# Two weight products regrouped and two loads moved beside an edge pass, in a graph network kernel

## The chip, the cores and the metric

The kernel runs on one core of a Trainium2 chip. The metric is the device time of one execution in microseconds; a measurement is the median over executions. Engines are named as in the profile: PE (TensorE, matrix products; its weight loads stand apart as PEld), DVE (VectorE), ACT (ScalarE), POOL (GpSimd) and SP (SyncE, which here only starts DMAs).

## The reference, cut to what matters

There are 12,500 nodes with 64 features and 212,500 edges. Four graph layers follow each other, each fed by the rectified layer norm of x and added to x.

```python
h = maximum(layernorm(x), 0);  x = x + relational(h)   # two rounds, 65 edge types, root and residual weights
h = maximum(layernorm(x), 0);  x = x + cosine(h)       # begins with Wh = h @ W + b
h = maximum(layernorm(x), 0);  x = x + attention(h)
h = maximum(layernorm(x), 0);  x = x + propagate(h)    # ends with combined @ W.T + b, combined = (h + h1 + h2) * 0.3
```

A round of the relational layer is `relu(sum over types of mean @ W_r + h @ root + bias) + relu(h @ res_W + res_b)`.

## The kernel before, in words

Nodes lie in SBUF as 98 blocks of 128 (one node a partition), 64 columns each: `h`, `xt`, `acc` and `tab` have all blocks side by side. Everything is float32 except two helper products in bfloat16. The program is a row of blocks; in each block every engine has its own list of instructions with semaphore waits, and a block ends for all engines together. `signals.clear()` between blocks clears the semaphores and adds a barrier of all engines.

The long stretches are edge passes (`edge_pass`): 220 steps of 8 tiles of 128 edges. In each step POOL starts 8 indirect DMAs that gather 128 rows of 256 bytes or a little more (line 262), ACT prepares the indices of the step after next (line 283), DVE makes the 128x128 masks that place edges on nodes (line 390), and weighs the gathered rows (line 421 in the pass of kind `typed_again`), PE multiplies masks by messages (line 363), and DVE adds the sums to `acc` (line 472). Passes that look up something of the edge's own node also transpose masks (line 328) and multiply with them (line 339). Buffers are double: POOL may overwrite the rows of a step two steps later, once they have been weighed.

The relational layer's second round works so. A table of all 67 products of each node's `h` (65 types, the root weight, the residual weight) is written to DRAM as `typed_table`. The pass `typed1` gathers from it. Then SP loads x once more into the new tile `xt` (lines 1701 and 1702), and `relational_end(1, x3)` takes the root and residual products from the table in four pieces of 25 blocks, through two buffers `part` (line 1475), adds biases and `acc`, rectifies (lines 1493 to 1503) and adds to `xt`. Both tiles `xt` and `part` are allocated behind the pass.

`times_weights` is used twice: for the cosine layer (names `cos_...`) and for the output (`prop_...`). A pair of blocks (128 nodes by 2 x 64 columns) is one step; there are 49. ACT copies the pair out of `h` (line 568), PE transposes it into PSUM (line 584), ACT copies the transpose back (line 575), PE multiplies its upper and its lower half by the 64x64 weight, one after the other (line 589), and DVE's `consume` adds a bias or adds 0.3 of the result to `xt` (lines 1718 and 1788). The buffers are double; the first three and last two steps are written out, the rest are loops.

Of the kernel before, what the change touches and what calls it, by code (L numbers as in the profile page):

```python
# [28 lines left out]
P = 128  # L29
D = 64  # L30
# [142 lines left out]


def edge_pass(nc, name, kind, c, rec, f_index, f_local, acc, aw, table=None, tw=0,
              own=None, ow=0, own_row=None, acc_row=None, region_row=None, beside=None):

# [14 lines left out]
    with ExitStack() as ctx:  # L192
# [53 lines left out]
            return found[:, :, 0:(G // 2) * w].rearrange("p h (j w) -> p h j w", w=w)  # L246

        with nc.Block() as block:
            if gathers:
                @block.gpsimd  # L250
                def _(pool):
                    def step(s):

                        pool.wait_ge(staged, s.g + 1)

                        if kind == "plain":
                            wait_positive(pool, summed, s.g - 1)
                        else:
                            wait_positive(pool, weighed, (s.g - 1) * KW)
                        pool.sem_inc(pool_turn, 1)  # L260
                        for j in range(G):
                            pool.indirect_dma_start(  # L262
                                rows[s.slot][:, j, :], None, table,
                                bass.IndirectOffsetOnAxis(ap=index[s.slot][:, j:j + 1], axis=0),
                            ).then_inc(gathered[s.slot], 16)
                    over_steps(pool, NG, step)
            else:
                @block.gpsimd
                def _(pool):
                    beside["pool"](pool)  # L270
# [110 lines left out]
            def _(dve):  # L381
# [92 lines left out]
                def step(s):  # L474
# [6 lines left out]
                    if kind == "attention":  # L481
                        weigh_attention(s)

                dve.memset(acc[:, :], 0.0).then_inc(cleared, 1)
                dve.memset(zeros[:, :], 0.0).then_inc(cleared, 1)
                dve.wait_ge(cleared, 2)
# [54 lines left out]
                                             op0=ALU.max, op1=ALU.mult).then_inc(done, 1)  # L541


def times_weights(nc, name, c, h, w2, f, consume, k):

    pairs = NB // 2  # L550
    with ExitStack() as ctx:
        pair = [ctx.enter_context(nc.sbuf_tensor(f"{name}_pair{s}", [P, P], F32)) for s in range(2)]
        ht = [ctx.enter_context(nc.sbuf_tensor(f"{name}_ht{s}", [P, P], F32)) for s in range(2)]
        tp = [ctx.enter_context(nc.psum_tensor(f"{name}_tp{s}", [P, 512], F32)) for s in range(2)]
        out = [ctx.enter_context(nc.psum_tensor(f"{name}_out{s}", [P, 2, 512], F32)) for s in range(2)]
        names = ["copied", "turned", "turned_out", "product", "used", "copy_turn"]
        copied, turned, turned_out, product, used, copy_turn = (
            signals.new(f"{name}_{n}") for n in names)

        with nc.Block() as block:  # L560
            @block.scalar
            def _(act):
                def copy_in(s):

                    if not s.first():
                        wait_positive(act, turned, s.g - 1)
                        act.sem_inc(copy_turn, 1)
                    nc.scalar.copy(pair[s.slot][:, :], h[:, bass.ds(s.g * P, P)]).then_inc(copied, 1)  # L568

                def step(s):  # L570
                    copy_in(s)
                    act.wait_ge(turned, s.g + 1)

                    wait_positive(act, product, s.g - 1)
                    nc.scalar.copy(ht[s.slot][:, :], tp[s.slot][:, 0:P]).then_inc(turned_out, 1)  # L575
                over_pairs(act, step)

            @block.tensor
            def _(pe):
                def step(s):  # L580
                    pe.wait_ge(copied, s.g + 1)

                    wait_positive(pe, turned_out, s.g - 1)
                    pe.transpose(tp[s.slot][:, 0:P], pair[s.slot][:, :], c["ident"][:, :]).then_inc(turned, 1)  # L584
                    pe.wait_ge(turned_out, s.g + 1)

                    wait_positive(pe, used, (s.g - 1) * k)
                    for j in range(2):
                        mm = pe.matmul(out[s.slot][:, j, 0:f], ht[s.slot][D * j:D * j + D, :], w2[D * j:D * j + D, 0:f],  # L589
                                       start=True, stop=True)  # L590
                    mm.then_inc(product, 1)
                over_pairs(pe, step)

            @block.vector
            def _(dve):
                def step(s):
                    dve.wait_ge(product, s.g + 1)
                    consume(dve, s, out[s.slot][:, :, 0:f], used)
                over_pairs(dve, step)


YW = 7 * D
# [744 lines left out]
def gnn_kernel(nc, x, src, dst, edge_type_65, edge_weight, edge_weight_n2, L0_gnn_W, L0_gnn_root, L0_gnn_bias,  # L1347
# [9 lines left out]
    with ExitStack() as ctx:  # L1357
# [92 lines left out]
        def relational_end(l, x_tile=None, beside=None):  # L1450

            BP = -(-NB // 4)
            pieces = [(k, k % 2, slice(k * BP, min((k + 1) * BP, NB))) for k in range(4)]
            K = 3 if x_tile is None else 4
            with ExitStack() as inner:
                part = [inner.enter_context(nc.sbuf_tensor(f"part{l}_{s}", [P, BP, 2 * D], F32)) for s in range(2)]
                loaded = [signals.new(f"rel{l}_loaded{s}") for s in range(2)]  # L1460
                done, cut = signals.new(f"rel{l}_done"), signals.new(f"rel{l}_cut")
                products = typed_table.rearrange("(b p r) d -> p b (r d)", p=P, r=RT)
                with nc.Block() as block:
                    if beside is not None:
                        @block.gpsimd
# [3 lines left out]
                    @block.sync  # L1469
                    def _(sp):  # L1470
                        for k, s, at in pieces:
                            if k >= 2:

                                sp.wait_ge(done, K * (k - 1))
                            sp.dma_start(part[s][:, 0:at.stop - at.start, :], products[:, at, R * D:RT * D]).then_inc(loaded[s], 16)

                    @block.scalar
                    def _(act):
# [205 lines left out]
                        pool_s(pool)  # L1684
        load_order(nc, "load_b", order_b, rec_b)
        signals.clear()
        edge_pass(nc, "typed1", "typed_again", c, rec_a, 0, 2, acc, D, table=typed_table, tw=D, acc_row=row_a, region_row=tiles_a[64:65, :])
        signals.clear()
        xt = sb("xt", [P, NB * D])
        x3 = xt[:, :].rearrange("p (b d) -> p b d", d=D)  # L1690
        with ExitStack() as inner:
            cleared, loaded = (signals.new(n) for n in ("x_cleared", "x_loaded"))
            with nc.Block() as block:
                @block.vector
                def _(dve):
                    dve.memset(xt[:, (NB - 1) * D:NB * D], 0.0).then_inc(cleared, 1)

                @block.sync
                def _(sp):
                    sp.wait_ge(cleared, 1)  # L1700
                    sp.dma_start(x3[:, 0:NB - 1, :], x[0:(NB - 1) * P, :].rearrange("(b p) d -> p b d", p=P)).then_inc(loaded, 16)
                    sp.dma_start(x3[0:NLAST, NB - 1, :], x[(NB - 1) * P:N, :]).then_inc(loaded, 16)
                    sp.wait_ge(loaded, 32)
        relational_end(1, x3)

        def rows(ap, n):
            return ap.unsqueeze(1).broadcast_to([P, NB, n])
# [5 lines left out]

        normalize(nc, "norm1", x3, h3, acc3)
        with ExitStack() as inner:
            def consume(dve, s, res, used):
                to = tab[:, bass.ds(s.g * (2 * WIDE), 2 * WIDE)].rearrange("p (b w) -> p b w", w=WIDE)[:, :, 0:D]
                dve.tensor_tensor(to, res, rows_of["b_cos"][:, :].unsqueeze(1).broadcast_to([P, 2, D]), ALU.add).then_inc(used, 1)
# [64 lines left out]
            ("v", lambda: v.tensor_tensor(h3, h3, acc3[:, :, 0:D], ALU.add)),  # L1783
        ])

        def consume(dve, s, res, used):
            to = xt[:, bass.ds(s.g * (2 * D), 2 * D)].rearrange("p (b d) -> p b d", d=D)
# [34 lines left out]
```

## Time and profile before

| what | us |
|---|---|
| median of 3 runs | 17106.94 (17105.68 to 17107.61) |
| profiled execution | 17102.71 |
| its span, first to last instruction | 17100.1 |
| busy in the span: PE, DVE, ACT, POOL | 10166.5, 6356.1, 2105.8, 11780.9 |

POOL is busy 69% of the span and PE 59%, nearly all of it in the edge passes. The mean granted clock of PE over the span is 0.555 of 2.4 GHz; the two levels are 1.00 (2.4 GHz) and 0.50 (1.2 GHz). In the profile's rows L12 is line 12 of the kernel, times are microseconds from the span's start, and the text in square brackets is how long the engine had been idle and what ended that.

### The profile page before, as it was taken

The page shows a single profiled execution, that of the slowest core. Times are in us where ns is not written, and L with a number is a line of the kernel's source. Part 1 is how long each engine was busy: PE and PEld are TensorE (multiplying, and loading weights), DVE is VectorE, ACT ScalarE, POOL GpSimd, SP SyncE. Part 2 cuts the span into 40 slices and gives each one's busy share as a digit, 9 for nine tenths or more (in the row PEclk, how much of TensorE's full clock was granted, in tenths as well). Part 3 has the DMA queues.
Part 4 walks back from the last instruction along what each step waited for, and adds up shares of the span by engine and source line. Part 5 has one row for each costly group of instructions (what it writes and reads, how often), then busy time and mean ns, then how long its engine had stood idle before and what let it go on. Part 6 is the DMA issues. An engine that isn't in the chain of part 4 may idle for free. (4 is left out here: it accounts for less than half of the span.)

```text
span 17100.1 us, 187744 instructions
## 1 busy us (share of the span) xinstructions
PE 10166.5 (59%) x47588; PEld 8583.0 (50%) x47589; DVE 6356.1 (37%) x8776; ACT 2105.8 (12%) x4597; POOL 11780.9 (69%) x12590
## 2 busy tenths in 40 slices
PE   6703488888682444437888868888834444344444
PEld 3302388877332333327777758888723333333333
DVE  8887844444202222234444442222231111211111
ACT  5500011111460000011111111111100000000000
POOL 2377777777677777737777757777657777677775
PEclk9855555555795555555555555555555555555555
DMA  8700011111691111121111131111211111111111
GB/s 268 276 2 10 5 26 26 26 26 26 215 314 26 26 26 26 26 41 30 27 27 27 27 27 27 27 27 27 25 30 28 28 28 28 33 28 28 27 28 28
DMA packets 788014, 854.98 MB, mean 50 GB/s; under 512 B 329788, under 2 KB 617212, under 8 KB 787708
## 3 DMA queue, kind: packets, MB, share of 16 engines
q0 software_dynamic: 392288, 368.31, 12.2%
q1 hardware_dynamic: 395676, 486.09, 8.7%
q8 instruction: 21, 0.34, 0.0%
q14 instruction: 29, 0.24, 0.0%
HBM read 395.97 MB, written 457.57 MB: 50 GB/s over the span
## 5 line engine op out<-in xcount | busy, mean ns | idle before, releaser
L262 POOL DMA_INDIRECT prop_rows<-node_table,prop_index x3520 | 3329.1, 946 | 1284.2 <-issue 1084.1
L262 POOL DMA_INDIRECT typed_rows<-typed_table,typed_index x3520 | 3329.2, 946 | 1154.4 <-issue 1122.7
L363 PE MATMUL prop_sums<-prop_rows,prop_mask 128*128 128x64 f32 x7040 | 1615.2, 424 | 2651.7 <-DMA prop_rows<-node_table,prop_index 2651.7
L363 PEld LDWEIGHTS prop_sums<-prop_rows,prop_mask 128*128 128x128 f32 x7040 | 1534.6, 330 | 2907.4 <-issue 2907.4
L363 PE MATMUL typed_sums<-typed_msg,typed_mask 128*128 128x64 f32 x7040 | 1542.2, 410 | 1597.5 <-DVE typed_msg L421 1326.3
L363 PEld LDWEIGHTS typed_sums<-typed_msg,typed_mask 128*128 128x128 f32 x7040 | 1463.6, 317 | 1872.7 <-issue 1872.7
L262 POOL DMA_INDIRECT cosine_rows<-node_table,cosine_index x1760 | 1664.7, 946 | 809.4 <-issue 519.7
L262 POOL DMA_INDIRECT attention_rows<-node_table,attention_index x1760 | 1664.6, 946 | 741.5 <-issue 716.8
L1261 POOL DMA_INDIRECT order_b<-move_b_what,move_b_at x1664 | 1637.1, 984 | 649.9 <-issue 562.5
L390 DVE TENSOR_TENSOR prop_mask<-rec_a,prop_held 128x1024 f32<-128x1024 f32 x440 | 537.1, 1221 | 3617.7 <-PE prop_sums L363 3617.6
L363 PE MATMUL attention_sums<-attention_msg,attention_mask 128*128 128x65 f32 x3520 | 807.6, 421 | 266.6 <-DVE attention_msg L461 266.6
L363 PEld LDWEIGHTS attention_sums<-attention_msg,attention_mask 128*128 128x128 f32 x3520 | 767.3, 330 | 372.5 <-issue 372.5
L363 PEld LDWEIGHTS cosine_sums<-cosine_msg,cosine_mask 128*128 128x128 f32 x3520 | 598.2, 264 | 533.0 <-issue 533.0
L363 PE MATMUL cosine_sums<-cosine_msg,cosine_mask 128*128 128x64 f32 x3520 | 636.5, 356 | 381.7 <-DVE cosine_msg L448 381.7
L390 DVE TENSOR_TENSOR typed_mask<-rec_a,typed_held 128x1024 f32<-128x1024 f32 x440 | 535.6, 1217 | 749.2 <-PE typed_sums L363 749.2
L339 PE MATMUL cosine_found<-tab,cosine_mask_t 128*128 x3520 | 802.1, 419 | 8.5 <-issue 2.3
L339 PE MATMUL typed_found<-tab,typed_mask_t 128*128 x3520 | 786.7, 414 | 5.3 <-issue 1.5
L339 PEld LDWEIGHTS cosine_found<-tab,cosine_mask_t 128*128 128x128 f32 x3520 | 772.4, 332 | 25.6 <-issue 24.7
L339 PEld LDWEIGHTS attention_found<-s_src,attention_mask_t 128*128 128x128 f32 x3520 | 777.2, 333 | 1.1 <-issue 1.1
L339 PE MATMUL attention_found<-s_src,attention_mask_t 128*128 x3520 | 773.2, 350 | 0.8 <-ACT attention_mask_t L296 0.8
L339 PEld LDWEIGHTS typed_found<-tab,typed_mask_t 128*128 128x128 f32 x3520 | 763.3, 328 | 10.9 <-issue 10.7
L719 PE MATMUL y_out<-y_w,y_ht 128*128 128x448 bf16 (+1 forms) x1960 | 684.6, 349 | 63.7 <-ACT y_buf L744 27.0
(308 smaller groups left out, 14163.4 us busy)
## 6 DMA issues: line engine op xcount, KB each, us to landing
typed_table<-y_buf SPq DMA_DIRECT2D x442, 448.0 KB, 3.5
typed_table<-spare SPq DMA_DIRECT2D x440, 448.0 KB, 3.6
typed_rows<-typed_table,typed_index POOLq DMA_INDIRECT x3520, 2.4
prop_rows<-node_table,prop_index POOLq DMA_INDIRECT x3520, 2.4
cosine_rows<-node_table,cosine_index POOLq DMA_INDIRECT x1760, 2.4
attention_rows<-node_table,attention_index POOLq DMA_INDIRECT x1760, 2.4
order_b<-move_b_what,move_b_at POOLq DMA_INDIRECT x1664, 2.1
node_table<-tab SPq DMA_DIRECT2D x8, 1666.0 KB, 15.8
```

The costliest lines, as they stand in the source:

```text
L262: pool.indirect_dma_start(rows[s.slot][:, j, :], None, table, bass.IndirectOffsetOnAxis(ap=index[s.slot][:, j:j + 1], axis=0),).then_inc(g ...
L339: mm = pe.matmul(found[:, j // each, (j % each) * ow:(j % each) * ow + ow], mask_t[:, j, :], own[:, bass.ds(offsets[j], ow)], start=(j % e ...
L363: mm = pe.matmul(sums[s.slot][:, bass.ds(regions[j], aw)], mask[s.slot][:, j, :], what, start=False, stop=(j == G - 1), skip_group_check=True)
L390: dve.tensor_tensor(mask[s.slot][:, :, :], loc, numbers.unsqueeze(1).broadcast_to([P, G, P]), ALU.is_equal).then_inc(masked, 1)
L719: pe.matmul(o, first, w11[:, at], start=True, stop=False)
L1261: pool.indirect_dma_start(table, bass.IndirectOffsetOnAxis(ap=at[s.slot][:, j:j + 1], axis=0), what[s.slot][:, j, :], None).then_inc(moved ...
```

## The change

Two things are changed. First, `times_weights` works in groups of four pairs, 13 groups (the last has one pair), all written out with no loop. PE transposes four pairs straight from `h` into one PSUM bank; ACT copies the bank back in one instruction; the weight stands twice on the diagonal of a 128x128 tile `both` that is zero elsewhere, so that one product of 128 rows by 128 columns does both blocks of a pair; DVE consumes eight blocks at once. PE's order puts the transposes of group q+1 ahead of the products of group q. DVE makes `both` at the beginning.

Second, `xt` is allocated ahead of the second typed pass, and SP loads x and the first two product pieces inside that pass's block (`loads`), after DVE has cleared the last block of `xt` (`clear_first`). The two buffers `part` now lie in `tab`, which this pass does not use. The block that loaded x and one `signals.clear()` are gone; the third and fourth pieces are loaded as before.

```diff
 def edge_pass(nc, name, kind, c, rec, f_index, f_local, acc, aw, table=None, tw=0,
-              own=None, ow=0, own_row=None, acc_row=None, region_row=None, beside=None):
+              own=None, ow=0, own_row=None, acc_row=None, region_row=None, beside=None, loads=None, clear_first=None):
...
         with nc.Block() as block:
+            if loads is not None:
+                @block.sync
+                def _(sp):
+                    loads(sp)
...
+                if clear_first is not None:
+                    clear_first(dve)
                 dve.memset(acc[:, :], 0.0).then_inc(cleared, 1)
...
-def times_weights(nc, name, c, h, w2, f, consume, k):
+def times_weights(nc, name, c, h, w2, consume):
     pairs = NB // 2
+    groups = [(q, q % 2, q * GROUP, min(GROUP, pairs - q * GROUP)) for q in range(-(-pairs // GROUP))]
...
             @block.scalar
             def _(act):
...
+                for q, s, first, n in groups:
+                    act.wait_ge(turned, q + 1)
+                    wait_positive(act, product, q - 1)
+                    nc.scalar.copy(ht[s][:, 0:n * P], tp[s][:, 0:n * P]).then_inc(turned_out, 1)
             @block.tensor
             def _(pe):
...
+                def transposes(q, s, first, n):
+                    wait_positive(pe, turned_out, q - 1)
+                    for k in range(n):
+                        mm = pe.transpose(tp[s][:, k * P:(k + 1) * P], h[:, (first + k) * P:(first + k + 1) * P], c["ident"][:, :])
+                    mm.then_inc(turned, 1)
+                transposes(*groups[0])
+                for q, s, first, n in groups:
+                    if q + 1 < len(groups):
+                        transposes(*groups[q + 1])
+                    if q == 0:
+                        pe.wait_ge(filled, 3)
+                    pe.wait_ge(turned_out, q + 1)
+                    wait_positive(pe, used, q - 1)
+                    for k in range(n):
+                        mm = pe.matmul(out[s][:, k * P:(k + 1) * P], ht[s][:, k * P:(k + 1) * P], both[:, :], start=True, stop=True)
                     mm.then_inc(product, 1)
             @block.vector
             def _(dve):
...
+                dve.memset(both[:, :], 0.0).then_inc(filled, 1)
+                dve.wait_ge(filled, 1)
+                for at in (0, D):
+                    dve.tensor_copy(both[at:at + D, at:at + D], w2[at:at + D, 0:D]).then_inc(filled, 1)
+                for q, s, first, n in groups:
+                    dve.wait_ge(product, q + 1)
+                    consume(dve, slice(2 * first, 2 * (first + n)), out[s][:, 0:n * P].rearrange("p (b w) -> p b w", w=D), used)
...
-        edge_pass(nc, "typed1", "typed_again", c, rec_a, 0, 2, acc, D, table=typed_table, tw=D, acc_row=row_a, region_row=tiles_a[64:65, :])
-        signals.clear()
         xt = sb("xt", [P, NB * D])
...
+            parts = relational_parts(None, 1)
+            def loads(sp):
+                sp.wait_ge(x_cleared, 1)
+                sp.dma_start(x3[:, 0:NB - 1, :], x[0:(NB - 1) * P, :].rearrange("(b p) d -> p b d", p=P)).then_inc(x_loaded, 16)
+                sp.dma_start(x3[0:NLAST, NB - 1, :], x[(NB - 1) * P:N, :]).then_inc(x_loaded, 16)
+                for k, s, at in relational_pieces()[0:2]:
+                    relational_load(sp, k, s, at, *parts)
+                sp.wait_ge(x_loaded, 32)
+            edge_pass(nc, "typed1", "typed_again", c, rec_a, 0, 2, acc, D, table=typed_table, tw=D, acc_row=row_a, region_row=tiles_a[64:65, :],
+                      loads=loads, clear_first=lambda dve: dve.memset(xt[:, (NB - 1) * D:NB * D], 0.0).then_inc(x_cleared, 1))
+            relational_end(1, x3, parts=parts)
...
-            times_weights(nc, "cos", c, h, w_cos, D, consume, 1)
+            times_weights(nc, "cos", c, h, w_cos, consume)
...
-        times_weights(nc, "prop", c, h, w_out, D, consume, 1)
+        times_weights(nc, "prop", c, h, w_out, consume)
```

## Rows read from the trace of the kernel before

**Rows 1.** Page, costliest groups: busy, mean ns of one | idle before, releaser.

```profile
L262 POOL DMA_INDIRECT typed_rows<-typed_table,typed_index x3520 | 3329.2, 946 | 1154.4 <-issue 1122.7
```

**Rows 2.** Timeline behind the second typed pass: start, us, engine, line, operation.

```profile
7503.77 0.69 DVE L472 TENSOR_TENSOR acc<-acc,typed_sums 128x512 f32 x1 [3.44 <-PE typed_sums L363]
...
7523.00 4.88 SPq L1475 DMA_DIRECT2D part<-typed_table  x2
7531.74 3.49 DVE L1493 TENSOR_TENSOR part<-part,biases 128x3200 f32<-128x3200 f32 x1 [26.33 <-DMA part<-typed_table]
```

**Rows 3.** Timeline behind the last edge pass.

```profile
16997.51 6.69 DVE L1782 TENSOR_TENSOR acc<-acc,inv_deg 128x6272 f32<-128x6272 f32 x1 [0.32 <-PEq L248]
```

**Rows 4.** Timeline of the cosine stage: its first copy, and one step.

```profile
7596.67 0.30 ACT L568 COPY cos_pair<-h 128x128 f32<-128x128 f32 x1 [7.89 <-PEq L507]
...
7620.27 0.47 PE L584 MATMUL cos_tp<-ident,cos_pair 128*128 128x128 f32 x1
...
7620.78 0.27 ACT L575 COPY cos_ht<-cos_tp 128x128 f32<-128x128 f32 x1 [0.99 <-PE cos_tp L584]
...
7621.10 0.69 PE L589 MATMUL cos_out<-w_cos,cos_ht 64*128 64x64 f32 x4 [0.35 <-ACT cos_ht L575]
```

**Rows 5.** Tile `cos_out`: ns min/median/max, first and last start.

```profile
L1718 DVE TENSOR_TENSOR tab<-cos_out,b_cos x49: 291/292/293, 7598.6 to 7668.3; 128x128 f32 x44, 128x128 f32<-128x128 f32 x5
```

**Rows 6.** Tile `prop_out`, the same columns.

```profile
L1788 DVE SCALAR_TENSOR_TENSOR xt<-prop_out,xt x49: 290/292/292, 17013.1 to 17082.9; 128x128 f32 x44, 128x128 f32<-128x128 f32 x5
```

**Rows 7.** Timeline of PE, early and in the attention pass.

```profile
349.60 0.63 PE L906 MATMUL counts_ps<-rec_a,ones 128*128 128x98 f32 x2
...
11003.00 3.52 PE L339 MATMUL attention_found<-s_src,attention_mask_t 128*128 x16
```

**Rows 8.** Groups of PE by form: busy us, mean ns of one | idle before.

```profile
L906 PE MATMUL counts_ps<-rec_a,ones 128*128 128x98 f32 x4 | 1.3, 421 | 0.0
```

**Rows 9.** Timeline of a copy of 512 columns out of PSUM.

```profile
1442.04 0.59 ACT L1165 COPY rec_a<-items_tp 128x512 f32<-128x512 f32 x1 [86.92 <-PE items_tp L1157]
```

**Rows 10.** Windows: us, busy of PE, PEld, DVE, ACT, POOL, granted clock, DMA, GB/s.

```profile
7759.00:7762.40 3.40, 3.40 (x17) 3.36 (x17) 1.22 (x1) 0.00 (x0) 2.60 (x3) 0.50 0.16 31
7762.40:7765.80 3.40, 2.89 (x13) 2.20 (x12) 2.29 (x7) 1.27 (x3) 2.48 (x4) 0.53 0.11 21
7765.80:7769.20 3.40, 2.09 (x17) 1.96 (x17) 1.56 (x4) 0.00 (x0) 2.48 (x4) 0.97 0.15 31
...
10100.00:12370.00 2270.00, 2012.44 (x9164) 1893.92 (x9165) 641.84 (x1089) 300.96 (x874) 1652.81 (x1748) 0.50 0.16 27
```

**Rows 11.** Timeline of PE, cosine pass and the second table's making.

```profile
7762.96 1.91 PE L328 MATMUL cosine_turned<-ident,cosine_mask 128*128 128x128 f32 x8
...
7766.99 1.99 PE L363 MATMUL cosine_sums<-cosine_msg,cosine_mask 128*128 128x64 f32 x16 [1.70 <-DVE cosine_msg L448]
...
4448.99 0.61 PE L705 MATMUL y_tp<-ident_b,y_pair 128*128 128x128 bf16 x4 [129.54 <-ACT y_pair L1659]
...
4450.74 0.58 PE L719 MATMUL y_out<-y_w,y_ht 128*128 128x448 bf16 x1
...
4454.77 0.35 PE L721 MATMUL y_out<-y_w,y_ht 128*128 128x448 bf16 x1
```

**Rows 12.** Timeline of the second typed pass, first message and third step's first gather.

```profile
5279.94 0.69 DVE L421 TENSOR_TENSOR typed_msg<-typed_rows,typed_weights 128x512 f32<-128x512 f32 x1 [2.40 <-DMA typed_rows<-typed_table,typed_index]
...
5288.64 0.95 POOL L262 DMA_INDIRECT typed_rows<-typed_table,typed_index  x1 [0.30 <-issue]
```

**Rows 13.** Lines 262 (5300 to 7510) and 1261 (4315 to 4345): landing.

```profile
DMA to landing us min/median/max: 2.3/2.4/3.0
...
DMA to landing us min/median/max: 2.7/5.3/5.9
```

**Rows 14.** Timeline of the first layer's end: loads, and a scatter.

```profile
4321.01 14.45 SPq L1475 DMA_DIRECT2D part<-typed_table  x2
...
4332.48 1.56 POOL L1261 DMA_INDIRECT order_b<-move_b_what,move_b_at  x1 [0.30 <-issue]
```

More of the change, by code:

```diff
@@ L541, in _ @@
                                              op0=ALU.max, op1=ALU.mult).then_inc(done, 1)
-def times_weights(nc, name, c, h, w2, f, consume, k):
+GROUP = 4
+def times_weights(nc, name, c, h, w2, consume):
     pairs = NB // 2
+    groups = [(q, q % 2, q * GROUP, min(GROUP, pairs - q * GROUP)) for q in range(-(-pairs // GROUP))]
     with ExitStack() as ctx:
-        pair = [ctx.enter_context(nc.sbuf_tensor(f"{name}_pair{s}", [P, P], F32)) for s in range(2)]
-        ht = [ctx.enter_context(nc.sbuf_tensor(f"{name}_ht{s}", [P, P], F32)) for s in range(2)]
+        both = ctx.enter_context(nc.sbuf_tensor(f"{name}_both", [P, P], F32))
+        ht = [ctx.enter_context(nc.sbuf_tensor(f"{name}_ht{s}", [P, GROUP * P], F32)) for s in range(2)]
         tp = [ctx.enter_context(nc.psum_tensor(f"{name}_tp{s}", [P, 512], F32)) for s in range(2)]
[L555 to L558, printed above, removed]
+        out = [ctx.enter_context(nc.psum_tensor(f"{name}_out{s}", [P, 512], F32)) for s in range(2)]
+        names = ["filled", "turned", "turned_out", "product", "used"]
+        filled, turned, turned_out, product, used = (signals.new(f"{name}_{n}") for n in names)
         with nc.Block() as block:
@@ L562, in _ @@
             def _(act):
[L563 to L575, printed above, removed]
@@ L1449, in gnn_kernel, with relational_parts, relational_load, relational_pieces @@
         ])
-        def relational_end(l, x_tile=None, beside=None):
+        def relational_parts(ctx, l):
             BP = -(-NB // 4)
-            pieces = [(k, k % 2, slice(k * BP, min((k + 1) * BP, NB))) for k in range(4)]
+            if ctx is None:
+                part = [tab[:, s * (BP * 2 * D):(s + 1) * (BP * 2 * D)].rearrange("p (b w) -> p b w", w=2 * D) for s in range(2)]
+            else:
+                part = [ctx.enter_context(nc.sbuf_tensor(f"part{l}_{s}", [P, BP, 2 * D], F32)) for s in range(2)]
+            return part, [signals.new(f"rel{l}_loaded{s}") for s in range(2)]
+        def relational_load(sp, k, s, at, part, loaded):
+            products = typed_table.rearrange("(b p r) d -> p b (r d)", p=P, r=RT)
+            sp.dma_start(part[s][:, 0:at.stop - at.start, :], products[:, at, R * D:RT * D]).then_inc(loaded[s], 16)
+        def relational_pieces():
+            BP = -(-NB // 4)
+            return [(k, k % 2, slice(k * BP, min((k + 1) * BP, NB))) for k in range(4)]
+        def relational_end(l, x_tile=None, beside=None, parts=None):
+            pieces = relational_pieces()
             K = 3 if x_tile is None else 4
             with ExitStack() as inner:
-                part = [inner.enter_context(nc.sbuf_tensor(f"part{l}_{s}", [P, BP, 2 * D], F32)) for s in range(2)]
-                loaded = [signals.new(f"rel{l}_loaded{s}") for s in range(2)]
+                part, loaded = relational_parts(inner, l) if parts is None else parts
                 done, cut = signals.new(f"rel{l}_done"), signals.new(f"rel{l}_cut")
-                products = typed_table.rearrange("(b p r) d -> p b (r d)", p=P, r=RT)
                 with nc.Block() as block:
@@ L1474, in _ @@
                                 sp.wait_ge(done, K * (k - 1))
-                            sp.dma_start(part[s][:, 0:at.stop - at.start, :], products[:, at, R * D:RT * D]).then_inc(loaded[s], 16)
+                            if k >= 2 or parts is None:
+                                relational_load(sp, k, s, at, part, loaded)
                     @block.scalar
@@ L1691, in gnn_kernel @@
         with ExitStack() as inner:
[L1692 to L1704, printed above, removed]
+            parts = relational_parts(None, 1)
+            x_cleared, x_loaded = (signals.new(n) for n in ("x_cleared", "x_loaded"))
+            def loads(sp):
[8 more added lines that the diff above has]
+            relational_end(1, x3, parts=parts)
         def rows(ap, n):
@@ L1715, in gnn_kernel, with consume @@
         with ExitStack() as inner:
[L1716 to L1719 removed]
+            def consume(dve, at, res, used):
+                n = at.stop - at.start
+                dve.tensor_tensor(tab3[:, at, 0:D], res, rows_of["b_cos"][:, :].unsqueeze(1).broadcast_to([P, n, D]), ALU.add).then_inc(used, 1)
+            times_weights(nc, "cos", c, h, w_cos, consume)
         in_a_row(nc, "norms", [
```

19 lines of the change are left out of this document (2 added, 17 removed).

## The prediction, made before the changed kernel was run

> **What bounds the kernel now.** The page comes first: the dearest lines are the indirect gathers of the edge passes, which GpSimd issues 1760 at a time for each pass, 946 ns each plus about 0.3 us of issue [rows 1]. The change leaves their number as it is. It touches what lies between passes, so I then read the timeline at three seams, each a stretch in which one chain alone runs. Behind the second typed pass DVE ends its last sum at 7503.77 + 0.69 = 7504.46 and starts on the products at 7531.74; in between only SP's two loads run, one behind the other, and DVE names the DMA as what ended its wait [rows 2]. The cosine stage (`times_weights`) runs from ACT's first copy at 7596.67 to DVE's 49th addition at 7668.3 + 0.29, which is 71.9 us [rows 4, 5]. The output stage's 49 additions start between 17013.1 and 17082.9, 69.8 us apart, those of the cosine stage 69.7 [rows 5, 6], so I give it 71.9 as well. Divided by 49 pairs that is 1.47 us a pair, in which ACT and DVE are idle most of the time: transpose, copy, products and addition follow each other one pair at a time, and PE is held between its 0.47 us transpose and its 0.69 us of products by ACT's copy [rows 4]. What sets the end of these stages is latency, not an engine.
>
> **The seam behind the typed pass.** The load of x, one block, one clear of semaphores and the wait for the first two product pieces go from the seam to the front of the pass. What is left is a block's beginning; where one block follows an edge pass with no clear between, DVE idles 0.32 us [rows 3]. So 7531.74 - 7504.46 = 27.28 becomes 0.32: 27.0 us saved. Pieces three and four are loaded as before, each while DVE works on the piece ahead. Pieces one and two took 8.7 us together [rows 2], one about 4.4 us as an estimate, and DVE's first instruction of a piece alone is 3.49 us with three more behind it, so this stays hidden; uncovered it would cost 4.4 us twice.
>
> **What the moved loads meet.** SP issues four DMAs in the pass's first microseconds, and the bulk of some 26 us (7505 to 7531.74) now runs beside GpSimd's gathers. SP has nothing else in the pass, and its wait for x holds up nobody before the block's end. DVE's added clearing of 64 columns stands ahead of masks that are ready 2.40 us before the first gathered rows [rows 12], so it costs nothing; without that cover it would be a fraction of a microsecond. The gathers are what could suffer. They land in 2.4 us at the median of this pass [rows 13]. Where twelve scatters of the first layer's end ran while SP loaded the same kind of product pieces, they landed in 5.3 us at the median and 5.9 at most [rows 13, 14]: 2.9 to 3.5 us late. GpSimd begins the gathers of the third step at 5288.64; it needs that buffer's first contents used, which was so at 5279.94 + 0.69 = 5280.63 [rows 12]. That is 8.0 us in hand, more than 3.5, so GpSimd does not stop and the pass ends when it did: 0 us. From the other side: if no gather moved until about 30 us of bulk is through, GpSimd would stop once, for the 8 to 12 us that are left behind what it has in hand. I take 0, because the row with loads and indirect transfers side by side is the nearest, and keep 12 us for the range.
>
> The Trainium skill ("DMA: Bandwidth & Descriptors", section Queues, rings and completion order) says each DMA engine takes turns between its queues a packet at a time; the 5.3 us landings agree, and by it too the price is 0.
>
> **The weights stages: work on PE.** Gone are 49 copies of a pair, the waits on them, and loop control; ACT makes 13 copies of up to 512 columns and DVE 13 additions. PE gets 49 transposes (one pass each) and 49 products of 128 rows by 128 columns in float32, which the trace shows as two passes each in place of four narrow ones: three passes a pair. No row has such a product of 128 columns, so it is bounded. Two passes of 98 columns take 0.63 us, one alone 0.42, so they stand 0.21 us apart; sixteen passes of a single column take 3.52 us, 0.22 each at most [rows 7, 8]. One column is as dear as 98: the pass waits for its weight load, and the streaming runs under that. Eight transposes of 128 columns take 1.91 us, and (1.91 - 0.42)/7 = 0.21 [rows 11]. So a product pass of 128 columns costs between 0.213 us (all under the load) and 0.43 us (load, then as long a stream); I take 0.213, as the transposes have the same columns. At the present clock a pair costs 3 x 0.213 = 0.64 us.
>
> The other engines stay below that: per group of four ACT needs 0.59 us for 512 columns [rows 9] and DVE 0.69 us (the same size from PSUM, [rows 2]), against PE's 12 x 0.213 = 2.56 us. The order written out for PE puts the next group's transposes ahead of this group's products, so ACT's copy runs under products. Filling the block-diagonal weight (a clearing and two 64-column copies on DVE) runs under the first transposes and ACT's first copy; uncovered it would cost under 1 us.
>
> **The clock.** All of this runs at 0.50, the 1.2 GHz level, today. In the cosine pass the clock rose to 2.4 GHz behind the stretch 7762.4 to 7765.8, in which PE made transposes and the 512-column clearing, and not behind 7759.0 to 7762.4, in which it was busy throughout, with look-ups [rows 10]. Sixteen passes then took 1.99 us, 0.124 each with the tail of the last [rows 11]; half of 0.213 is 0.107; I take 0.115. In the second table's making PE began at 4448.99 after an idle time and its products changed from 0.58 to 0.35 us at 4454.77, 5.8 us on [rows 11]. The new stage has PE occupied without a break by transposes and 128-column products, denser than any stretch of the cosine pass, so I expect the clock to rise once, as late as there, 5.8 us in. By then 9 pairs are done; 40 pairs at 3 x 0.115 = 0.345 take 13.8 us. To these 19.6 come 0.6 for the end of the last pass and DVE's last addition (0.29, [rows 5]) and 1.2 for some 25 switches between groups (an estimate, 0.05 us each, the gap between ACT's copy and the products behind it in today's step [rows 4]): 21.4 us. Even then PE's 1.38 us a group is above ACT's and DVE's. Saved: 71.9 - 21.4 = 50.5 us, twice.
>
> **The sum.** 27.0 + 2 x 50.5 = 128.0 us. The profiled execution took 17102.7 us (its span is 17100.1); 17102.7 - 128.0 = 16974.7. The median of the runs, 17106.9, is 4.2 us above it, so I say 16979 us.
>
> **Rivals.**
> *The clock stays at 1.2 GHz or comes and goes.* For it: in the attention pass PE was busy 2012 of 2270 us and the clock never left 0.50 [rows 10]. Against it: those look-ups have one column. Price: 49 x 0.64 + 0.8 (the last pass is longer) + 1.2 = 33.4 us a stage, 38.5 saved twice, with the seam 104.0: 17003 us. Here a rule speaks against me: the Trainium skill ("TensorE: Matmul & The Clock Gate", Part 4: PE-mode transpose) says that the full clock does not engage for transposes, which are not counted as busy like other work; by it the stage could stay at the low level, as in this rival. The rise behind 7762.4 to 7765.8 [rows 10, 11] disagrees. Chance 0.15.
> *The passes do not overlap with their loads:* 0.43 us a product pass at the low clock and about half at the high one, a pair 1.07 and 0.56 us; in 5.8 us 5 pairs, then 44 x 0.56 = 24.6, with 1.8 for ends and switches 32.2 us, 39.7 saved twice: 17001 us. The 98-column passes, no dearer than those of one column, speak against it [rows 7]. The Trainium skill ("TensorE: Matmul & The Clock Gate", Part 3, The mechanism) says that a weight load overlaps a running product only where their row groups differ, which 128 rows leave no room for; [rows 7] disagree. Chance 0.04.
> *The gathers queue behind the loads:* GpSimd stops once, 8 to 12 us, 16987 to 16991 us. Chance 0.08.
> *Slower:* the typed pass's gathers take longer to issue with SP's loads set up in the same block. Twelve scatters that ran beside SP's loads and DVE's additions took up to 1.56 us and more [rows 13, 14] in place of the gathers' 0.95. All 1760 gathers stand on GpSimd's path, so the gain is gone at 128.0/1760 = 0.073 us more for each, and the kernel is slower by 34 us (0.2%) at 0.092; at 0.1 us it would be 16979 + 176 = 17155 us. Against it: the stretched scatters began when DVE's additions did, not with the loads, and the pass's own vector work leaves its gathers at 0.95 [rows 12, 14] and is unchanged. Chance 0.02.
>
> **Numbers.** The forecast has 0.70; 0.01 is left for a stage that gains nothing. A measurement of this kernel tells 0.2% (34 us) from no change. All but the last rival are faster by more: faster 0.95, same 0.03, slower 0.02. The range goes from 16967 (the clock up from the first pass, passes of 0.107 us, nothing lost at switches: 16.3 us a stage, 138.2 saved, 16969, and 2 us for the seam) to 17012 (the clock low and GpSimd stopped for 9 us).
>
> **What would show it.** DVE's idle time ahead of line 1493 falls to about 0.3 us; gathers of the first three steps land in 5 to 6 us with GpSimd's issue unbroken; the pass keeps its length. In both stages PE has no gap above 0.2 us, passes stand 0.21 us apart and then 0.11, the granted clock reads 1.00 in most of the stage, and DVE's 13 additions start 1.4 us apart. Wrong would be: clock 0.50 throughout, passes 0.43 us apart, PE waiting for ACT or DVE at the high clock, or GpSimd idle in the pass's first 40 us.

## The result, and the profile after

The changed kernel takes 16973.17 us (median of 4 runs, 16971.4 to 16976.24); the kernel before, run beside it, takes 17106.49 (4 runs, 17105.68 to 17107.61). The ratio is 0.9923, with a 95% interval from 0.991 to 0.9935: 133.3 us are saved, where 128.0 had been forecast. The profiled execution took 16974.47 us, its span is 16972.7. In its rows the gathers are line 267 (262 before), the weighing of rows line 426 (421), the sums line 477 (472), the products' additions line 1517 (1493), and in the two stages the transposes are line 585, ACT's copies 577, the products 598, DVE's additions 1740 and 1810.

**The seam.** This is the timeline of the changed kernel behind the second typed pass, and further on where the third piece begins; it answers to [rows 2].

```profile
7493.64 0.69 DVE L477 TENSOR_TENSOR acc<-acc,typed_sums 128x512 f32 x1 [3.44 <-PE typed_sums L368]
7494.65 3.49 DVE L1517 TENSOR_TENSOR tab<-tab,biases 128x3200 f32<-128x3200 f32 x1 [0.32 <-PEq L248]
...
7510.87 1.82 DVE L1527 TENSOR_TENSOR xt<-xt,tab 128x1600 f32<-128x1600 f32 x1
7512.62 3.48 DVE L1517 TENSOR_TENSOR tab<-tab,biases 128x3200 f32<-128x3200 f32 x1
```

DVE's wait for a DMA, 26.33 us in [rows 2], is now the 0.32 us of a block's beginning. The third piece follows the second with no wait, so its load stays hidden.

**The pass that carries the loads.** The timeline of its first microseconds, with rows of SP, GpSimd and DVE; it answers to [rows 12].

```profile
5260.81 0.80 SPq L1719 DMA_DIRECT2D xt<-in_x_dram  x1
5261.65 13.80 SPq L1720 DMA_DIRECT2D xt<-in_x_dram  x1
5261.79 0.98 POOL L267 DMA_INDIRECT typed_rows<-typed_table,typed_index  x1 [23.47 <-ACT typed_index L288]
...
5270.58 0.94 POOL L267 DMA_INDIRECT typed_rows<-typed_table,typed_index  x1 [0.30 <-issue]
...
5275.50 4.96 SPq L1470 DMA_DIRECT2D tab<-typed_table  x2
...
5278.22 0.69 DVE L426 TENSOR_TENSOR typed_msg<-typed_rows,typed_weights 128x512 f32<-128x512 f32 x1 [7.40 <-DMA typed_rows<-typed_table,typed_index]
...
5281.82 0.94 POOL L267 DMA_INDIRECT typed_rows<-typed_table,typed_index  x1 [0.30 <-issue]
...
5287.43 0.69 DVE L426 TENSOR_TENSOR typed_msg<-typed_rows,typed_weights 128x512 f32<-128x512 f32 x1 [3.35 <-DMA typed_rows<-typed_table,typed_index]
```

The last gather of the first step begins at 5270.58, and DVE can weigh the step's rows only at 5278.22: 7.64 us, where such a gather lands in 2.4 us at the median [rows 13]. GpSimd does not notice: the first gather that overwrites this buffer begins at 5281.82, and the buffer was used up at 5278.22 + 0.69 = 5278.91. The margin, 8.0 us before [rows 12], is down to 2.9. The second step's gathers were used 6.9 us after the last of them began (5280.57 to 5287.43). The pass runs from 5261.79 to 7493.64 + 0.69 = 7494.33, which is 2232.54 us.

**The two stages.** First the timeline of the cosine stage's beginning and end (it answers to [rows 4]), then the windows with their columns as in [rows 10], then the tile `prop_out` with the columns of [rows 6].

```profile
7559.81 1.57 PEld L585 LDWEIGHTS cos_tp<-ident,h 128*128 128x128 f32 x8 [66.49 <-issue]
7559.84 1.94 PE L585 MATMUL cos_tp<-ident,h 128*128 128x128 f32 x8 [66.33 <-PEq L514]
...
7561.66 1.78 PEld L598 LDWEIGHTS cos_out<-cos_both,cos_ht 128*128 128x128 f32 x8 [0.29 <-issue]
7561.69 2.05 PE L598 MATMUL cos_out<-cos_both,cos_ht 128*128 128x128 f32 x8
...
7565.96 1.06 PE L598 MATMUL cos_out<-cos_both,cos_ht 128*128 128x128 f32 x8
...
7578.70 0.89 DVE L1740 TENSOR_TENSOR tab<-cos_out,b_cos 128x512 f32<-128x512 f32 x2 [0.31 <-PE cos_out L598]
```

```profile
7559.80:7563.20 3.40, 3.36 (x15) 3.10 (x16) 0.54 (x3) 1.17 (x2) 0.00 (x0) 0.50 0.02 7
7563.20:7566.60 3.40, 3.40 (x25) 3.40 (x25) 1.38 (x2) 1.02 (x2) 0.00 (x0) 0.75 0.00 0
7566.60:7579.60 13.00, 12.39 (x111) 12.16 (x110) 7.12 (x11) 5.10 (x10) 0.00 (x0) 1.00 0.01 1
16935.80:16956.00 20.20, 19.34 (x147) 18.85 (x147) 9.04 (x16) 7.29 (x13) 0.00 (x0) 0.86 0.00 1
```

```profile
L1810 DVE SCALAR_TENSOR_TENSOR xt<-prop_out,xt x13: 280/692/692, 16939.8 to 16955.5; 128x512 f32<-128x512 f32 x12, 128x128 f32<-128x128 f32 x1
```

The cosine stage lasts from 7559.81 to 7578.70 + 0.89 = 7579.59: 19.8 us, where it took 71.9. The output stage goes from PE's first load at 16935.84 to DVE's last addition at 16954.91 + 0.89 = 16955.80: 20.0 us. In the cosine stage PE is busy in nearly every microsecond and the clock goes from 0.50 to 1.00 in the second window. A mean of 0.75 says that half of those 3.4 us was at either level; with one rise that puts it near 7564.9, 5.1 us after PE began. Eight passes take 2.05 us at the low level and 1.06 at the high one; with the last pass's own 0.276 us taken off, the high level has (1.06 - 0.28)/7 = 0.11 us a pass.

Lastly the chain of work that ended last, for two groups of the output stage at the high clock (start, us, what):

```profile
16948.55 0.44 PE prop_tp L585 x4
16948.99 0.89 PE prop_out L598 x8
16949.88 0.44 PE prop_tp L585 x4
16950.31 0.89 PE prop_out L598 x8
```

A group takes 0.44 + 0.89 = 1.33 us, PE alone stands in the chain, and 1.33 is twelve passes of 0.111: changing from products to transposes costs nothing.

### The profile page after: what moved, and what is told of

Its sections match the earlier page's. It is cut to its first block and busy times, and to the rows that moved or that the text cites. A ratio compares the mean times of both kernels' runs of the same rounds, so it can differ in the third digit from the quotient of the medians.

```text
span 16972.7 us, 186006 instructions
## 1 busy us (share of the span) xinstructions
PE 10099.5 (60%) x47392; PEld 8563.1 (50%) x47393; DVE 6350.5 (37%) x8710; ACT 2066.5 (12%) x4427; POOL 11751.7 (69%) x12590
```

## The experiments

**One part at a time.** The first kernel has the seam's part alone, with `times_weights` and its callers as before:

```diff
-def times_weights(nc, name, c, h, w2, consume):
+def times_weights(nc, name, c, h, w2, f, consume, k):
...
-            times_weights(nc, "cos", c, h, w_cos, consume)
+            times_weights(nc, "cos", c, h, w_cos, D, consume, 1)
```

> The change's second part alone (loads of x and of two product pieces beside the second typed pass); the two weights stages as before. If the moved loads are hidden by GpSimd's issue, DVE idles 0.3 us ahead of the products instead of 27.3, the typed pass keeps its length from first gather to last sum (2235.9 us in the profile of before, 2232.5 in that of after), and the time falls by 27 us, to about 17079. If the gathers queue behind the loads (rival), GpSimd stops once in the first three steps, the pass is 8 to 12 us longer and the time is 17087 to 17091.

Measured: 17079.45 us (10 runs, 17075.94 to 17083.37) against 17105.79 for the kernel before beside it, ratio 0.9984 (0.9975 to 0.9994): 26.3 us saved (10 to 43 by that interval). The timeline of this kernel behind the pass shows the same 0.32 us, and from the last sum to the cosine pass's first gather it takes 178.9 us, 27.3 less than the kernel before in its second trace (206.2, see the end of this section):

```profile
7494.76 0.69 DVE L477 TENSOR_TENSOR acc<-acc,typed_sums 128x512 f32 x1 [3.44 <-PE typed_sums L368]
7495.77 3.49 DVE L1514 TENSOR_TENSOR tab<-tab,biases 128x3200 f32<-128x3200 f32 x1 [0.32 <-PEq L248]
```

The second has the two stages alone, and loads x and the pieces behind the pass as before:

```diff
+        edge_pass(nc, "typed1", "typed_again", c, rec_a, 0, 2, acc, D, table=typed_table, tw=D, acc_row=row_a, region_row=tiles_a[64:65, :])
+        signals.clear()
...
-            edge_pass(nc, "typed1", "typed_again", c, rec_a, 0, 2, acc, D, table=typed_table, tw=D, acc_row=row_a, region_row=tiles_a[64:65, :],
-                      loads=loads, clear_first=lambda dve: dve.memset(xt[:, (NB - 1) * D:NB * D], 0.0).then_inc(x_cleared, 1))
-            relational_end(1, x3, parts=parts)
...
+        relational_end(1, x3)
```

> The change's first part alone (groups of four pairs, block-diagonal weight); the seam as before. If the two parts are independent, each stage takes about 20 us instead of 71.9, the clock rises some 3.5 us into each, and the time falls by 104 us to about 17002. If the stages' gain needed the other part or fell to something between the stages (longer stores of the node table), less than 95 us would be left: above 17012.

Measured: 17001.13 us (4 runs), ratio 0.9939 (0.9922 to 0.9956): 104.7 us saved. The two parts add up, 26.3 + 104.7 = 131.0, against 133.3 for both together, a difference that the intervals don't resolve; that the parts disturb each other shows nowhere. The clock rose 4.0 and 5.1 us after PE's first load, not some 3.5, and the stages took 19.3 and 19.8 us.

**How near the gathers were to stopping.** Ten loads of x, one behind the other, in place of one; x is the same in the end.

```diff
-                sp.dma_start(x3[:, 0:NB - 1, :], x[0:(NB - 1) * P, :].rearrange("(b p) d -> p b d", p=P)).then_inc(x_loaded, 16)
-                sp.dma_start(x3[0:NLAST, NB - 1, :], x[(NB - 1) * P:N, :]).then_inc(x_loaded, 16)
+                for k in range(10):
+                    if k > 0:
+                        sp.wait_ge(x_loaded, 32 * k)
+                    sp.dma_start(x3[:, 0:NB - 1, :], x[0:(NB - 1) * P, :].rearrange("(b p) d -> p b d", p=P)).then_inc(x_loaded, 16)
+                    sp.dma_start(x3[0:NLAST, NB - 1, :], x[(NB - 1) * P:N, :]).then_inc(x_loaded, 16)
...
-                sp.wait_ge(x_loaded, 32)
+                sp.wait_ge(x_loaded, 320)
```

> The changed kernel, but SP loads x ten times over, one load behind the other, ahead of the two product pieces, so that loads run beside some 17 steps of the typed pass and not beside two. If queues take turns and a step's gathers only land later (7 to 8 us instead of 2.4), GpSimd keeps its 1.25 us a gather, the pass stays within 2 us of 2232.5 and the time is that of the changed kernel. If loads hold gathers up for good (rival), GpSimd stops in each of these steps for 2 us or more and the pass is 30 us or more longer.

Measured: 16982.39 us (4 runs, 16979.67 to 16984.75), ratio 0.9927 (0.991 to 0.9944). Both expectations missed: it is 9.2 us more than the changed kernel, neither nothing nor tens of us. The intervals of the two ratios overlap, so the price is read from the traces. GpSimd's timeline in this kernel, at the pass's 113th and 114th gathers, and then the same place in the changed kernel:

```profile
5400.73 0.94 POOL L267 DMA_INDIRECT typed_rows<-typed_table,typed_index  x1 [0.30 <-issue]
5401.98 0.94 POOL L267 DMA_INDIRECT typed_rows<-typed_table,typed_index  x1 [0.30 <-issue]
5410.10 0.94 POOL L267 DMA_INDIRECT typed_rows<-typed_table,typed_index  x1 [7.17 <-issue]
```

```profile
5401.64 0.94 POOL L267 DMA_INDIRECT typed_rows<-typed_table,typed_index  x1 [0.30 <-issue]
5404.76 0.94 POOL L267 DMA_INDIRECT typed_rows<-typed_table,typed_index  x1 [2.17 <-issue]
```

With one load or ten, GpSimd issues the first 113 gathers of this pass at an even pace, 1.25 us apart, though in the ten-load kernel DVE waits up to 8.1 us for a step's rows where it waits some 4 in the changed kernel. But both kernels pause at the 114th gather, and beside the loads that pause grows by 7.17 - 2.17 = 5.0 us. The pass is longer by 5.4. So queueing step by step is out, and the price is paid at one place. Of the rest, 3.7 us stand in the cosine pass of that trace (2287.9 against 2284.2 us), which the edit does not touch. That pass is as long in two kernels without the ten loads (2287.2 with the halves, 2286.3 without look-ahead, both below), so they are not needed for it; why is open.

**What the block-diagonal product and the clock are each worth.** The cosine stage alone with two products of 64 rows and 64 columns a pair, each half in a PSUM bank of its own, in the new groups and order; the output stage is left as changed.

```diff
+                        if halves:
+                            for j in range(2):
+                                mm = pe.matmul(out[s][:, j * 512 + k * D:j * 512 + (k + 1) * D], ht[s][D * j:D * j + D, k * P:(k + 1) * P],
+                                               w2[D * j:D * j + D, 0:D], start=True, stop=True)
+                            continue
...
+            times_weights(nc, "cos", c, h, w_cos, consume, halves=True)
```

> The changed kernel, but the cosine stage multiplies the two 64-row halves of a pair one after the other with the plain weight (four narrow passes of 64 rows and 64 columns a pair, as before the change, in banks of their own) and keeps groups and look-ahead; the output stage keeps the block-diagonal product, so both forms stand in one execution. If each pass costs its own weight load, a pair costs five loads, 0.53 us at the high clock and 1.07 at the low, and the cosine stage takes 28 us or more where the output stage takes 20. If halves in different rows of the array load and run side by side, a pair costs about three loads and the stages are within 2 us of each other. If narrow passes keep the clock low (1.2 GHz), the granted clock of the cosine stage reads 0.50 and it takes 35 us or more.

Measured: 16993.01 us (one run). The windows of both stages, and then the timeline of one group of the cosine stage:

```profile
7559.00:7597.00 38.00, 36.04 (x245) 30.73 (x245) 9.85 (x18) 7.29 (x13) 0.00 (x0) 0.50 0.00 1
16953.00:16975.00 22.00, 19.74 (x147) 19.26 (x147) 9.71 (x17) 7.29 (x13) 0.00 (x0) 0.83 0.00 1
```

```profile
7575.12 1.11 PE L585 MATMUL cos_tp<-ident,h 128*128 128x128 f32 x4
7575.24 0.69 DVE L1749 TENSOR_TENSOR tab<-cos_out,b_cos 128x512 f32<-128x512 f32 x1 [2.25 <-PE cos_out L600]
7576.16 1.78 PEld L600 LDWEIGHTS cos_out<-w_cos,cos_ht 64*128 64x128 f32 x16 [0.33 <-issue]
7576.16 1.97 PE L600 MATMUL cos_out<-w_cos,cos_ht 64*128 64x64 f32 x16
...
7578.18 0.69 DVE L1749 TENSOR_TENSOR tab<-cos_out,b_cos 128x512 f32<-128x512 f32 x1 [2.25 <-PE cos_out L600]
...
7595.22 0.89 DVE L1749 TENSOR_TENSOR tab<-cos_out,b_cos 128x512 f32<-128x512 f32 x2 [1.61 <-PE cos_out L600]
```

In one execution the halves' stage stays at 0.50 from end to end and lasts from 7559.53, PE's first load, to 7596.11, 36.6 us, while the block-diagonal output stage rises and takes about 20. Sixteen half passes load in 1.78 us, as long as eight whole ones do in the changed kernel (1.78): 0.11 us each, at the low clock. The two halves of a pair, which stand in different rows of the array, run side by side: in the trace they begin 7 ns apart, each load takes 0.33 us at the median, and pair follows pair by 0.213 us. The Trainium skill ("TensorE: Matmul & The Clock Gate", Part 3, The mechanism) describes this, tiles in different row groups at work together; the trace agrees. So at one clock the products of the halves cost PE the same as the block-diagonal ones, and a group costs 7578.18 - 7575.24 = 2.94 us against 12 x 0.213 = 2.56, most of the difference being the 0.33 us ahead of its products. So the condition of the second expectation held and its 2 us did not, because the third came in too: a clock of 0.50 and over 35 us. Of the 36.6 - 19.8 = 16.8 us between the two forms of the stage, (2.94 - 2.56) x 12 = 4.6 are such work, and the other 12, as an estimate, are the clock.

**What the order and the grouping are worth.** First without the look-ahead, each group's transposes right ahead of its own products:

```diff
-                transposes(*groups[0])
...
-                    if q + 1 < len(groups):
-                        transposes(*groups[q + 1])
+                    transposes(q, s, first, n)
```

> The changed kernel, but PE does each group's transposes right ahead of that group's products and not one group earlier, so PE waits for ACT's copy in each group, about 1.0 us (the end of the last transpose, the copy of 0.59, two semaphores). If the clock needs only work of 128 columns now and then, it rises and a stage takes 13 x (1.34 + 1.0) = 30 us. If it needs PE without such breaks, it stays at 1.2 GHz and a stage takes 13 x (2.56 + 1.0) = 46 us.

Measured: 17022.04 us (one run). The windows of the two stages, and a group of the second one:

```profile
7560.80:7597.00 36.20, 28.38 (x143) 24.42 (x143) 8.27 (x12) 6.70 (x12) 0.00 (x0) 0.65 0.00 0
16959.90:17003.40 43.50, 35.31 (x143) 30.23 (x143) 8.59 (x13) 6.70 (x12) 0.00 (x0) 0.50 0.00 0
```

```profile
16980.06 0.69 DVE L1808 SCALAR_TENSOR_TENSOR xt<-prop_out,xt 128x512 f32<-128x512 f32 x1 [2.91 <-PE prop_out L596]
...
16981.55 1.78 PEld L596 LDWEIGHTS prop_out<-prop_both,prop_ht 128*128 128x128 f32 x8 [1.08 <-ACT prop_ht L577]
...
16983.67 0.69 DVE L1808 SCALAR_TENSOR_TENSOR xt<-prop_out,xt 128x512 f32<-128x512 f32 x1 [2.92 <-PE prop_out L596]
```

A group takes 3.61 us, 2.53 of passes and 1.08 in which PE's loads wait for ACT's copy. To the wait comes the clock: it stays at 0.50 in the output stage (45.3 us, from 16958.1 to 17003.4) and averages 0.65 in the cosine stage (38.6 us, from 7559.0 to 7597.6). Against the changed kernel that is 25.3 and 18.8 us more. The waits are about 13 of each (twelve groups of 1.08), which leaves, as an estimate, 12 and 6 for the clock. The same list of instructions came out in two ways, one between the two expectations and one at the second.

Then groups of one pair, with the look-ahead:

```diff
-GROUP = 4
+GROUP = 1
```

> The changed kernel with groups of one pair: 49 groups written out, with look-ahead and the block-diagonal product, ACT and DVE with 49 small instructions again. If the look-ahead and the clock are what the change gains by, PE stays nearly without breaks (0.64 us a pair at the low clock, and two pairs in the 0.84 us of transpose, copy and product at the high one) and a stage takes 21 to 25 us. If grouping by four is needed, because of a wait per pair, the clock stays low and a stage takes 32 us or more.

Measured: 17012.99 us (one run), in which the edge passes of the typed and the output layers were 3 to 4 us longer than in the changed kernel (see the last section). So the stages are read by themselves, from the windows:

```profile
7572.00:7597.00 25.00, 24.55 (x145) 19.03 (x145) 14.31 (x49) 12.54 (x47) 0.00 (x0) 0.92 0.00 1
16968.50:16993.50 25.00, 24.60 (x145) 19.12 (x145) 14.30 (x49) 12.66 (x48) 0.00 (x0) 0.92 0.00 1
```

From PE's first load to DVE's last addition they take 26.0 us (7570.9 to 7596.9) and 25.9, a little more than the 21 to 25 expected, and the clock rises. With the look-ahead a pair costs 0.48 us at the high clock (the distance of DVE's additions there) against 0.33 in groups of four. The grouping is worth 6 us a stage, the look-ahead, with the clock that comes with it, 19 to 25.

**A version that stores beside the last stage.** In the changed kernel the output leaves in one store behind the last addition. Here SP stores blocks as `used` counts up, every three groups:

```diff
+            if store is not None:
+                @block.sync
+                def _(sp):
+                    store(sp, used)
...
+            for q in (3, 6, 9, 12):
+                a, b = done, min(2 * GROUP * q, NB - 1)
+                sp.wait_ge(used, q)
+                sp.dma_start(rows_out[:, a:b, :], x3[:, a:b, :]).then_inc(stored, 16)
+                done = b
+            sp.wait_ge(used, 13)
...
```

> The changed kernel, but the output is stored in five pieces beside the output stage, each as soon as three of the 13 groups (for the last, one) have been added, and not in one piece behind the stage. From DVE's last addition to the end the changed kernel takes 17 us, 14 of them the store's. If the stores run beside PE's work, 4 to 6 us of it are left and the time falls by 11 to 13 us, to about 16961. If the stores of small pieces hold each other up or begin late (rival), less than 5 us are saved.

Measured: 16966.47 us (4 runs, 16964.94 to 16984.13; the last is the profiled one), ratio 0.9916 (0.9899 to 0.9932) to the kernel before beside it (17110.26): 143.8 us saved, 10.5 more than the change saves on its own chip. The timelines of both ends, first of the changed kernel and then of this one (whose span ends at 16982.3):

```profile
16954.91 0.89 DVE L1810 SCALAR_TENSOR_TENSOR xt<-prop_out,xt 128x512 f32<-128x512 f32 x2 [0.31 <-PE prop_out L598]
16956.07 0.38 SPq L1817 DMA_DIRECT2D out_dram<-xt  x1
16956.50 13.88 SPq L1818 DMA_DIRECT2D out_dram<-xt  x1
```

```profile
16975.74 0.89 DVE L1815 SCALAR_TENSOR_TENSOR xt<-prop_out,xt 128x512 f32<-128x512 f32 x2 [0.31 <-PE prop_out L603]
16976.46 0.37 SPq L1824 DMA_DIRECT2D out_dram<-xt  x1
16976.88 2.93 SPq L1827 DMA_DIRECT2D out_dram<-xt  x1
16979.85 0.69 SPq L1828 DMA_DIRECT2D out_dram<-xt  x1
```

From DVE's last addition to the end it is 16972.7 - 16955.8 = 16.9 us in the changed kernel and 16982.3 - 16976.6 = 5.7 here. By the medians this kernel is ahead of both; the intervals of the two ratios overlap, so it is the 11.2 us of the end in the trace that show the gain.

**The kernel before once more,** as a trace from the same chip as the last runs.

> The kernel before, unchanged, profiled beside the others. In the profiles of the changed kernel and of the first four experiments each pass of the kinds typed and plain is 2232 us long and the node tables' stores land in 19 us at the median, in the first profile of before 2235.5 us and 15.8 us, also where the change touches nothing. If that is the chip or the execution, this profile has 2232 and 19 us; if the change did it, 2235.5 and 15.8.

Measured: 17109.92 us. From its second typed pass's last sum to the cosine pass's first gather it takes 206.18 us, and from the output pass's last sum to the end 102.90. In the changed kernel these are 126.20 and 50.88: 80.0 and 52.0 less. The six passes agree within 0.4 us, and the three other seams between passes are 0.7 to 1.2 us shorter. 80.0 and 52.0 are 132.0 of the 134.6 us between the two spans.

## Why the prediction was right, and where not

**The seam: 27.0 forecast, and it held.** DVE's idle time fell from 26.33 to 0.32 us, as [rows 3] gave it, and the part alone measured 26.3.

**The moved loads: the price of 0 held, the working behind it did not, so the 0 is in part luck.** The step that failed is "they landed in 5.3 us at the median and 5.9 at most", taken over from the scatters of [rows 13]: the first step's gathers were used 7.64 us after the last one began, 5.2 late where the sum allowed 3.5. SP moved x first, then two pieces, and the DMA engines' busy share, as the profile counts it, was 0.98 to 1.14 over 24 us. Of the 8.0 us in hand 2.9 were left. The ten-load run shows that what would have cost next is not the queueing of each step but the pause at the 114th gather, which the prediction had not seen; the changed kernel's loads had landed by about 5291.5 and did not meet it.

**The stages: 50.5 twice forecast, 52.1 and 51.9 measured.** The mechanism, one pass of 0.213 us and then half of it, was right. The term mis-sized most is "1.2 for some 25 switches", taken from the gap between ACT's copy and the products in [rows 4]: they cost 0, since a group's 1.33 us are twelve passes of 0.111. The other terms moved less: the clock rose 5.1 us in rather than 5.8 (which gives 0.3, one pair fewer at the low clock), a pass took 0.111 in place of 0.115 (0.5), and the end, DVE's last two additions, took 0.9 in place of 0.6. With them 21.4 - 1.2 - 0.3 - 0.5 + 0.3 = 19.7, against 19.8 measured. That the forecast's rise came so near is in part luck: in the nine stages of this form in the traces here the clock rose 4.0 to 6.3 us in, and they took 19.3 to 20.4 us.

**The base.** The forecast stands 5.8 us above the median. The stages are 1.6 and 1.4 of it, and 0.5 is the kernel before, which now ran at 17106.49. The last 2.3 are about what the three other seams are shorter by between the last two traces (2.8 us); the forecast had not counted these, and what shortens them was not tried.

**The rivals.** *The clock stays low* fell in this kernel, in both stages. It was no idle rival: the halves at 36.6 us and the order without look-ahead at 45.3 us show stages where it did happen, with almost the same work. The Trainium skill's rule that the full clock does not engage for transposes ("TensorE: Matmul & The Clock Gate", Part 4: PE-mode transpose) spoke for this rival too. The stage, a third of whose passes are transposes, reached 1.00 and kept it through 13.0 us. No run here has transposes alone, so the rule was not tried by itself. *The passes don't overlap their loads* fell: eight product passes of 128 columns took 2.05 us, not 3.4. *The gathers queue* and *the gathers stretch* fell too: issue stayed at 0.94 us a gather with 0.30 between them.

## What to carry to other kernels

A stage that hands each tile from ACT to PE, back to ACT, to PE again and to DVE, one pair at a time, was bound by latency here; grouping the work to a full PSUM bank and issuing the next group's transposes ahead of this group's products left PE alone in the chain. Check the granted clock of the new stage: here the same passes cost 0.213 or 0.111 us, and leaving 1.08 us of waiting in every group, with the clock that went with it, lost 44 of the 104 us that the two stages gain. Here bulk loads fitted beside a pass of indirect gathers because the gathers' lateness (5.2 us) stayed under the time for which the buffers were in hand (8.0), but work out that time from the first steps, and look for the pass's own pauses.

## What the runs showed of the hardware that was not expected

**GpSimd pauses by itself.** In the passes it stops for about 2 us more than usual at the 114th gather and at every 112th behind it, named "issue" in the trace; 2.17 in place of 0.30 us at 5404.76 above. That happens in the kernel before as well (2.00 us at the same gather of that pass). Beside bulk loads the one pause that met them grew to 7.17 us and ended at 5410.10, while SP, which waits for each load to land, issued its next at 5409.78. That the pause waits for what is under way fits with this; it was not tried by itself.

**Two lengths of a gather.** Executions of the same program come with 944 or 946 ns a gather. These are lines of the page's costliest groups, first of the kernel before's second trace, then of the store version's:

```profile
L262 POOL DMA_INDIRECT typed_rows<-typed_table,typed_index x3520 | 3321.4, 944 | 1154.8 <-issue 1123.8
```

```profile
L267 POOL DMA_INDIRECT typed_rows<-typed_table,typed_index x3520 | 3329.1, 946 | 1155.1 <-issue 1124.0
```

The trace that the prediction was made from has 946 as well [rows 1]; its passes of the typed and the output layers are 3 to 4 us longer than those of the second trace (1760 gathers by 2 ns are 3.5), but its stores of the node table land in 15.8 us at the median against 19.7, and its seams behind them are 4 to 5 us shorter, which outweighs it. In the store version the table's stores land in 19.6 us, nothing makes up for the gathers, and the profiled execution stands 16.6 to 19.2 us above the other three. The kernel before shows both lengths, so the change is not needed for either; what sets them is open.

**Which stages got the high clock.** The groups of one pair rose to 0.92 in the mean of both stages, the halves' stage stayed at 0.50 throughout though PE shows as little idle time in it (busy 36.04 of the 36.6 us), and without look-ahead the same list of instructions rose for a part of one stage and not at all in the other. What sets them apart was not tried.
